# GpSimd's order in a paged-attention kernel: normalising ahead of vc_lo, and cache gathers moved to later steps

## The edit

Five edits. (1) In step 0 GpSimd does both last rows of the softmax ahead of `vc_lo`, and in later steps one of the two. (2) The last two of four gathers of the second cache part move from step 0 to step 1. (3) The four gathers of turned keys, three in step 1 and one at the head of step 2, become four in step 2, the last of them behind the last `normalise` of the step. (4) At the start `inverse_rms_q(0)` goes behind `rope_sum_q(0, 1)`. (5) On VectorE `keys_low` is split, and in steps 1 to 6 `invert(n, 3)` goes between its two halves.

```diff
@@ GpSimd, first_scores (step 0)
                 rope_sum_q(1, 0)
-                gather_kv(1, range(2, 3))
                 rope_sum_q(1, 1)
                 inverse_rms_q(1)
-                cached_v_low(0)
                 normalise(0, 2)
                 normalise(0, 3)
-                gather_kv(1, range(3, CC))
+                cached_v_low(0)
@@ GpSimd, step
+                if n == 1:
+                    gather_kv(1, range(2, 3))
                 if cur:
                     gather_kt(n, 0)
...
                         wo_low(p, h)
+                        if n == 1 and h == WO_DVE:
+                            gather_kv(1, range(3, CC))
                         gather_kt(n, 1 + h - WO_DVE)
...
-                if nxt:
+                if nxt and m > 0:
                     inverse_rms_q(m)
                 if cur:
+                    normalise(n, 2)
                     cached_v_low(n)
-                    normalise(n, 2)
                     normalise(n, 3)
                 if m == 0:
                     rope_sum_q(0, 1)
+                    inverse_rms_q(0)
                     gather_kv(1, range(0, 2))
                 if cur:
                     gather_kt(n, 1 + WO_POOL)
@@ VectorE, step
                 if nxt and m > 0:
-                    keys_low(m)
+                    cached_keys_low(m)
+                if cur:
+                    invert(n, 3)
+                if nxt and m > 0:
+                    new_keys_low(m)
                     for i in range(len(q_banks(m))):
                         queries_low(m, i)
-                if cur:
-                    invert(n, 3)
@@ constants
-KT_GATHERS = {1: (1, 1, 0, 1), 2: (1,)}
+KT_GATHERS = {2: (1, 1, 1, 1)}
```

More of the change, by code:

```diff
@@ L941, in _, with cached_keys_low @@
                 wq_low(0, i)
-            def keys_low(m):
+            def cached_keys_low(m):
                 dve.wait_ge(kcT_hi_done, m + 1)
@@ L947, in keys_low, with new_keys_low @@
                 dve.tensor_tensor(low, whole, high.bitcast(F32), ALU.subtract).then_inc(kcT_lo_done, 1)
+            def new_keys_low(m):
                 dve.wait_ge(knT_hi_done, m + 1)
@@ L973, in first_scores @@
                 invert(0, 2)
-                keys_low(1)
+                cached_keys_low(1)
+                new_keys_low(1)
                 queries_low(1, 0)
@@ L988, in first_rotations @@
                 rope_q(0, 1)
-                keys_low(0)
+                cached_keys_low(0)
+                new_keys_low(0)
                 queries_low(0, 0)
```

## The computation

```python
x = x + einsum('bij,bkj->bik', x, weight[adapter_ids])        # per-sequence adapter, 512 wide
q, k, v = x @ Wq.T, x @ Wk.T, x @ Wv.T                        # 32 query heads, 8 groups of keys and values, 128 wide
q = rope(rmsnorm(q) * q_norm_w); k = rope(rmsnorm(k) * k_norm_w)
kc = k_cache[block_table].reshape(bsz, 512, 8, 128)           # 16 pages of 32 keys for each sequence
vc = v_cache[block_table].reshape(bsz, 512, 8, 128)
k_all, v_all = concat([kc, k]), concat([vc, v])               # 640 keys
scores = where(valid, einsum('bqhd,bkhd->bhqk', q, k_all) * SCALE, -1e30)
o = einsum('bhqk,bkhd->bqhd', softmax(scores), v_all)
x = x + o.reshape(bsz, 128, 4096) @ Wo.T
```

## Where the time went without the edit

| | us |
|---|---|
| median of 3 runs | 177.06 (176.55 to 177.14) |
| the profiled execution: time | 177.41 |
| its span on the slowest core | 175.6 |
| spans of the 8 cores | 172.6 to 175.6 |
| TensorE busy | 162.0 (92%) |
| VectorE busy | 141.6 (81%) |
| GpSimd busy | 140.5 (80%) |
| ScalarE busy | 123.2 (70%) |

### Profiler output for the unedited kernel

The page is one execution under the profiler, slowest core; times in us unless marked ns, Lnnn a source line. Parts: engine busy times, 40 slices in busy tenths (PEclk is TensorE's granted clock), DMA queues, the critical chain, the costliest instruction groups (busy, mean ns, idle before and its releaser), DMA issues.

```text
span 175.6 us, 3050 instructions; the slowest of 8 cores (172.6 to 175.6 us)
## 1 busy us (share of the span) xinstructions
PE 162.0 (92%) x999; PEld 140.8 (80%) x999; DVE 141.6 (81%) x320; ACT 123.2 (70%) x328; POOL 140.5 (80%) x151
## 2 busy tenths in 40 slices
PE   5799989880999999989999999999999999999992
PEld 1449969760998898879998999889988998997891
DVE  3393689979369985999897989999999996788741
ACT  2081679786358886878786889787978785786540
POOL 6880365799979999999989998999999999994050
PEclk9999999999589999999888999999999999999999
DMA  4899989999468045629997068415000500060001
GB/s 33 262 304 312 326 247 322 296 325 335 172 184 299 0 160 202 239 65 255 303 309 266 4 243 188 170 26 213 4 2 15 224 6 0 6 233 0 4 0 60
DMA packets 12133, 29.03 MB, mean 165 GB/s; under 512 B 852, under 2 KB 4694, under 8 KB 11094
## 3 DMA queue, kind: packets, MB, share of 16 engines
q1 hardware_dynamic: 10176, 22.02, 39.6%
q0 software_dynamic: 1936, 6.82, 11.8%
q10 hardware_dynamic: 6, 0.00, 0.0%
HBM read 27.53 MB, written 1.31 MB: 164 GB/s over the span
## 4 chain that ended last, share of the span: by engine, by line
PE 50%; POOL 20%; DVE 18%; issue 4%; ACT 2%; DMA 2%; ACTq 0%; DVEq 0%; POOLq 0%
POOL probs L420 6%; PE ps_late L1184 4%; PE ps_late L1186 3%; PE ps_late L1185 3%; DVE probs L866 3%; PE ps_early L1103 3%; PE ps_early L1222 3%; PE ps_scores L1168 3%; DVE pT_lo L878 3%; DVE w_lo L848 3%; PE ps_early L1249 3%; PE ps_out L1289 3%; PE ps_out L1290 3%; POOL rstd L445 3%; PE ps_out L1293 3%
## 5 line engine op out<-in xcount | busy, mean ns | idle before, releaser
L420 POOL TENSOR_SCALAR probs<-probs,row_inv 128x640 f32<-128x640 f32 x32 | 39.1, 1223 | 1.7 <-DVE row_inv L874 1.6
L592 ACT ACTIVATE probs<-probs,lowest 128x640 f32<-128x640 f32 x32 | 26.6, 833 | 6.9 <-DVE lowest L866 6.9
L414 POOL TENSOR_TENSOR wo_lo<-wo_raw,wo_hi 128x512 fp32r<-128x512 f32 x16 | 20.6, 1296 | 10.4 <-ACT wo_hi L587 10.4
L866 DVE CUSTOM_DVE_ANT_0 probs<-ps_scores,mask,rstd 128x640 f32<-128x640 f32 x28 | 24.6, 878 | 5.4 <-PE ps_scores L1168 4.4
L1184 PE MATMUL ps_late<-w_lo,yT_hi 128*128 128x256 f32 x88 | 26.1, 297 | 0.5 <-POOL w_lo L409 0.4
L1185 PE MATMUL ps_late<-w_hi,yT_hi 128*128 128x256 f32 x88 | 25.6, 291 | 0.0
L1186 PE MATMUL ps_late<-w_hi,yT_lo 128*128 128x256 f32 x88 | 25.6, 291 | 0.0
L587 ACT ACTIVATE wo_hi<-wo_raw 128x512 fp32r<-128x512 f32 x32 | 19.0, 632 | 2.8 <-PE ps_out L1293 2.8
L878 DVE TENSOR_TENSOR pT_lo<-ps_early,pT_hi 128x512 fp32r<-128x512 f32 x22 | 15.2, 690 | 4.4 <-ACT pT_hi L600 4.1
L569 ACT ACTIVATE w_hi<-w_raw 128x512 fp32r<-128x512 f32 (+1 forms) x36 | 18.6, 583 | 0.0
L1184 PEld LDWEIGHTS ps_late<-w_lo,yT_hi 128*128 128x128 f32 x88 | 17.6, 200 | 1.3 <-POOL w_lo L409 0.6
(11 more groups left out here) (178 smaller groups left out, 479.8 us busy)
## 6 DMA issues: line engine op xcount, KB each, us to landing
wo_raw<-out_w_t SPq DMA_DIRECT2D x8, 1024.0 KB, 6.0
w_raw<-qkv_w_t SPq DMA_DIRECT2D x7, 1024.0 KB
w_raw<-qkv_w_t SPq DMA_DIRECT2D x7, 512.0 KB, 7.6
w_raw<-qkv_w_t POOLq DMA_DIRECT2D x3, 512.0 KB, 6.3
kt_turned<-kt_raw SPq DMA_DIRECT2D x1, 1024.0 KB, 4.4
probs<-x_t SPq DMA_DIRECT2D x1, 256.0 KB, 4.3
out<-out_sb SPq DMA_DIRECT2D x2, 128.0 KB, 1.8
kv_raw<-kv_cache,kv_at POOLq DMA_INDIRECT x8, 6.6
```

Source lines behind the costliest of these rows:

```text
L414: pool.tensor_tensor(wo_lo[:, h, :], wo_raw[:, g % 2, h, :], wo_hi[:, h, :].bitcast(F32), ALU.subtract).then_inc(wo_lo_pool, 1)
L420: pool.tensor_scalar(row, row, row_inv[:, n % 2, h:h + 1], 1.0, ALU.mult, ALU.mult).then_inc(normed, 1)
L592: act.activation(row, row, ACT.Exp, bias=lowest[:, n % 2, h:h + 1], scale=-1.0, accum_out=row_sum[:, n % 2, h:h + 1]).then_inc(exp_done, 1)
L866: dve.tensor_tensor_reduce(probs[:, s, h, :].rearrange("p (j k) -> p j k", j=2), score_banks(n, h)[:, :, 0:KHALF], mask[:, :].rearrange("p ...
```

## Measured

The edit cost 7.5% of the run time.

| | before | after |
|---|---|---|
| median, us | 176.85 | 191.62 |
| ratio, 95% interval | | 1.0749 (1.0706 to 1.0791) |
| profiled execution, us | 177.41 | 189.58 |
| its span, slowest core, us | 175.6 | 187.8 |

The ratios in this text leave out executions in which one die ran at a lower clock; by this one the kernel after takes 176.85 x 1.0749 = 190.1 us, which is 13.2 us more.

A forecast was written before the change was run, and what follows sets the result against it. Bounds: GpSimd, almost never idle until about 70 us, then the transfer of group 5's weights. Sum: 99.4 - 88.8 = +10.6 us, backlog gives back 1.5, clock costs 0.5: +9.5 us, 186.5 us, range 182.5 to 190.5.

The forecast's parts named there:

- the weights are issued 12.6 us later: SyncE's queue: last gather near 80 us instead of 67.40, so group 5's weights are issued near 88.7 instead of 76.06.
- the 99.4 forecast: ScalarE in step 3: group 5's weights land near 99.4 us where it wants them near 87; it stands about 12 us.
- The 10.7 us: Transfer of group 5's weights: taken to land about 10.7 us after issue, before the change near 87 us.
- the backlog gives back 1.5 us, the clock costs 0.5: Around ScalarE's stall: backlog worked off gives back some 1.5 us; a lower granted clock after idle may cost about 0.5.
- the early wait shortens by some 2.4 us: Step 0: TensorE's 4.16 us wait for the fourth softmax row shrinks some 2.4 us, both rows going ahead of vc_lo.
- a gain of some 2 us stays if the weights land in time: Strongest opposite case: transfers run quicker alone, the early wait's gain of some 2 us stays, 175 us; faster 0.06.

## Looking back

### Why the prediction was right

The forecast was 186.5 us, slower by 9.5 us (its terms, 10.6 - 1.5 + 0.5, add up to 9.6), with a range of 182.5 to 190.5; by the ratio the kernel takes 190.1 us, slower by 13.2 us. The direction and the mechanism were right. The size was too small by 3.7 us, and 190.1 us is only just inside the range; the median of all ten runs, 191.62 us, is not.

**The main cause** of the slowdown is the place of the last gather of turned keys. It went from the head of step 2 (issued at 67.40 us) to behind its last softmax row (80.81 us). SyncE issues in program order: store of the gathered keys, reload, weights of group 5. The issue of the weights went from 76.06 to 90.93 us, and ScalarE stood 12.38 us in front of them, in the middle of its work of step 3, with TensorE (11.06 us) and GpSimd (11.61 us) stopped behind it. Shown both ways: with only this move put back the kernel took 0.9977 of the time of before; with only this move made, in the kernel before, it took 192.1 us and more against 176.3 us. That the larger part goes by the order in SyncE's queue, and not by the work on GpSimd, shows in the kernel whose weights of group 5 are issued ahead of store and reload, with the gathers as late as after the change: 1.0336 instead of 1.0749. The rest is the late gather by its own data: there ScalarE waits 5.54 us for the reloaded keys. The Trainium skill, DMA: Bandwidth & Descriptors, "Anatomy of one DMA — SWDGE (gpsimd) path", says that DMA engines don't wait on semaphores and that every such wait is on the issuing sequencer; the trace agrees, the weights being issued 0.85 us behind the reload, which had waited for the store.

The delay passes to the end nearly one to one. ScalarE's first operation on those weights, and the span of the slowest core:

| kernel | ScalarE, us | span, us | from there to the end, us |
|---|---|---|---|
| before | 88.77 | 175.6 | 86.8 |
| after | 100.02 | 187.8 | 87.8 |
| four gathers in step 2, the last one sooner | 92.67 | 178.5 | 85.8 |
| before, with the turned keys' gathers moved alone | 105.67 | 192.8 | 87.1 |

**The step "the weights are issued 12.6 us later"** was too small: 14.9 us. The last gather was issued at 80.81 instead of near 80, the store followed it by 4.0 us and not 3.35, and from store to weights took 6.1 us and not 5.3. The weights then landed in 9.1 us where 10.7 were taken, so that ScalarE went on at 100.0 us, near the 99.4 forecast. These two misses nearly cancel, which is luck: +11.25 us against +10.6. The 10.7 us was the median of two loads: the trace of before has 11.8 us for the weights of group 5 and 9.6 us for those of group 6. So before the change the weights of group 5 landed near 87.9 us, 0.9 us ahead of ScalarE's operation at 88.77.

**The step "the backlog gives back 1.5 us, the clock costs 0.5"**, a gain of 1.0 us for which no row was given, came out as a cost of 0.9 us. From ScalarE's operation to the last products of step 3 took 9.28 us before (88.77 to 98.05) and 8.34 us after (100.02 to 108.36): 0.94 us given back. Then step 4 took 1.8 us more, by the issues of the output weights in SyncE's queue, 16.85 us before (99.15 to 116.00) and 18.66 us after (109.46 to 128.12). In sum 11.25 - 0.94 + 1.8 = 12.1 us, of the 12.2 us between the two spans; the last 1.0 us of the 13.2 stands between these two executions and the ratio of all. The windows show the granted clock (us, busy us and count of TensorE and the others, PEclk, DMA share, GB/s; three stretches of after, two of before, and one of the kernel before with only the turned keys' gathers moved):

```profile
99.00:103.00 4.00, 0.48 (x1) 0.49 (x2) 1.85 (x5) 2.98 (x10) 0.15 (x1) 0.50 1.00 292
103.00:109.00 6.00, 6.00 (x24) 4.75 (x24) 4.62 (x10) 4.52 (x11) 5.09 (x6) 0.74 0.97 330
109.00:127.00 18.00, 18.00 (x110) 16.80 (x110) 16.06 (x32) 13.99 (x39) 15.44 (x16) 0.84 0.48 166
...
83.00:99.00 16.00, 16.00 (x94) 14.70 (x93) 13.65 (x31) 12.63 (x37) 14.50 (x16) 0.83 0.77 249
99.00:117.00 18.00, 17.81 (x118) 16.14 (x117) 17.08 (x35) 15.52 (x41) 16.55 (x17) 1.00 0.48 147
...
116.00:134.00 18.00, 17.91 (x118) 16.16 (x116) 16.31 (x33) 14.99 (x40) 15.38 (x16) 1.00 0.43 147
```

TensorE comes out of the idle time at 0.50, the lower level of 1.2 GHz. Step 4 is at 0.84 after the change and was at 1.00 before. But both kernels have one stretch of some 15 us at 0.81, and only its place differs: 83 to 97 us before, in step 3, and 111 to 126 us after, in step 4. The idle time is not shown to be its cause: before has it with no idle time ahead, and with only the turned keys' gathers moved TensorE stood 13.12 us and step 4 (116 to 134 us) was at 1.00. None of the five profiles of the experiments has such a stretch, and its cause stays open. Both the 0.94 us and the 1.8 us are measured across it, so what the backlog gave back and what the clock cost is not shown for each; only their sum is, 0.9 us lost where 1.0 us was to be gained.

**The step "the early wait shortens by some 2.4 us"** named the right place and was too small: the transposes of the first softmax started 4.07 us sooner and the wait went from 4.16 to 0.66 us. The pair of rows started 2.12 us sooner (38.22 instead of 40.34) and took 1.57 us instead of 3.52. Before, the pair (40.34 to 43.86 us) ran beside three of VectorE's subtractions that read two SBUF operands (40.27 to 42.68 us), as VectorE's timeline shows, and a fourth like them; after, all but its last 0.4 us is over when they begin at 39.40:

```profile
40.27 2.41 DVE L842 TENSOR_TENSOR w_lo<-w_raw,w_hi 128x512 fp32r<-128x512 f32 x3
...
39.40 4.31 DVE L845 TENSOR_TENSOR w_lo<-w_raw,w_hi 128x512 fp32r<-128x512 f32 x3
```

The Trainium skill, GPSIMD Engine Reference, "Specifications", says that GpSimd's SBUF interfaces are shared with VectorE, with contention when a VectorE instruction has two SBUF inputs. The trace agrees: the same two rows took 3.52 us beside them and 1.57 us almost without them. The cost does not vanish: after the change it falls on vc_lo (1.72 us instead of 1.27), on GpSimd's next low part of the weights (1.73 us instead of 1.29) and on VectorE's three subtractions (4.31 us instead of 2.41), for the last of which TensorE waits 1.07 us at 43.77.

**The step "a gain of some 2 us stays if the weights land in time"** was half right. With the turned keys' gathers put back the rest of the change gained only 0.23% (0.9955 to 1.0), not 2 us, and that is hardly clear of noise. The order edits alone gained 1.25% (2.2 us), and the second cache part, now gathered in step 1, took 1.8 us back: TensorE waited 3.31 us for it with the turned keys' gathers put back and all else changed, and not at all with those gathers in step 0. The prediction had not looked at that transfer.

### What to carry to other kernels

Before a DMA's issue is moved to relieve its engine, follow what stands behind it in program order on every queue: here a 1.1 us issue decided when an unrelated 512 KB of weights left, by way of a store, a reload and SyncE's order. A transfer with little slack before its first reader (here 0.9 us) is the place to look at, and a load that doesn't depend on the chain belongs ahead of it. On the engine itself, a new order can gain more than the work that it takes out of the way, because it also changes what another engine does at the same time: here 1.95 of the 4.07 us came from GpSimd's two rows no longer running beside VectorE's subtractions.

### What the runs showed of the hardware

- A gather of the second cache part took 8.22 us from issue to landing (47.91 to 56.13 us) when 1.5 MB of weights had been issued from 43.78 us on another queue. The chain of the kernel after shows it on the path that sets the end:

```profile
47.91 8.22 DMA kv_raw<-kv_cache,kv_at
56.18 0.67 PE ps_turn L1273 x4
```

  In the kernel with the order alone changed, a gather of the same size issued at 41.58 us, 2.7 us ahead of such weights (44.30 us), landed in 7.0 us, and one issued at 34.18 us, 4.4 us behind such weights (29.80 us), in 9.0 us. After the change a gather of turned keys, of as many rows and half of the bytes, issued in step 2 with little beside it, was followed by the store that waits for it within 4.0 us (80.81 to 84.84). By the Trainium skill, DMA: Bandwidth & Descriptors, "Queues, rings and completion order", a DMA engine goes round between the queue rows with work, packet by packet. The trace fits this, but no run here had a gather of this size with nothing beside it.
- The granted clock was at 0.50 behind short waits of TensorE as behind long ones. The windows of the kernel before (after a wait of 4.16 us), of the one with the last gather sooner (3.7 us) and of the kernel after (11.06 us, of which the last part is in the window):

```profile
43.90:49.00 5.10, 5.09 (x23) 5.09 (x24) 2.18 (x4) 1.71 (x3) 4.58 (x6) 0.50 0.43 151
...
96.00:99.00 3.00, 2.94 (x9) 2.51 (x10) 1.61 (x4) 1.51 (x5) 2.83 (x4) 0.50 1.06 384
...
96.00:106.00 10.00, 3.48 (x9) 2.65 (x10) 3.53 (x7) 4.50 (x13) 2.97 (x4) 0.50 0.97 290
```

  The slices of a page hide this: for the second of these kernels they read 0.7 and 0.8, because each covers 4.5 us of which only a part is at 0.50. Behind waits of 0.66 and 1.07 us, between 39 and 47 us in the kernel after, the clock stayed at 1.00.
